# Zero experts moved to ScalarE, routing of the next segment replanned, and a new order of work at the kernel's start and end

### Which function is being tuned?

```python
def ffn(x):                                  # x is the layernorm of the residual
    logits = einsum('btd,ed->bte', x, gate_w) + expert_bias      # 12 experts
    topk_logits, topk_idx = top_k(logits, 2)
    w = softmax(topk_logits) spread over the 12 experts
    h = silu(einsum('btd,efd->btef', x, w1))                     # 8 experts, 256 wide
    y = einsum('btef,edf->bted', h, w2)
    return einsum('bte,bted->btd', w[..., :8], y) + sum(w[..., 8:], -1)[..., None] * x

x = x + 0.5 * ffn(layernorm(x))
x = x + attention(layernorm(x))              # 16 heads of 8, a banded prior added to the scores
x = x + 0.5 * ffn(layernorm(x))
```

### What was edited?

- Zero experts: DVE no longer adds the weighted normalised row (16 or 8 instructions per segment). It computes a scale and a bias per token (three small instructions, of 8 or 16 columns), and ACT applies them to x_all, one instruction per tile: in block 0 for the segments 0 and 1, in the attention turn behind the block that routed it for the segments 2 to 8, in block 8 for segment 9.
- Start: the bf16 high parts of the expert weights are written by ACT between its two routings, and DVE takes both low parts behind the second routing. The scatter of segment 1 is paced by block 0. The clears of the larger buffers and two input loads are issued in the attention turns -1 and 1.
- Blocks: moments and roots come in halves of 8 tiles. The routing of the next segment follows a plan: rows normalised in the groups 3, 4, 6, 7 (before 6 to 9), slots in group 16 (before 18).
- End: the last 8 gathers of segment 7 (of 4 tiles) are issued while segment 9 is routed, ahead of the scatter of segment 9, not beside block 9.

```diff
+    def plan(nxt):
+        if not nxt:
+            return {}
+        nk = SEG[nxt][1] // 4
+        f = 7 + nk if nk == 4 else 8
+        at = {"stats": (0, 1, 2, 3)[:nk], "moments": (1, 3)[:nk // 2], "norm": (3, 4, 6, 7)[:nk],
+              "turn": (5, 6, 8, 9)[:nk], "gate": (6, 7, 9, 10)[:nk],
+              "first": (f,), "second": (f + 1,), "ranks": (f + 3,), "weigh": (f + 3,), "weights": (f + 3,),
+              "bases": (f + 4,), "slots": (f + 5,)}
...
 # sync
-            load_x(3)
-            clear(sizes[1], 0)
-            load_x(4)
-            clear(sizes[1], 1)
...
+                if b == -1:
+                    clear(sizes[1], 0)
+                    load_x(3)
+                if b == 1:
+                    clear(sizes[1], 1)
+                    load_x(4)
...
 # tensor, experts(q, nxt)
-                for g in range(max(ng + 2, 18 if nk else 0)):
+                for g in range(ng + 2):
...
 # scalar
+            def add_zero_expert(q, t):
+                wait(act, R["zero_ready"], q + 1)
+                xt = tile_cols(SEG[q][0] + t)
+                act.activation(xt, xt, ACT.Identity, bias=z_bias[:, q % 2, t:t + 1],
+                               scale=z_scale[:, q % 2, t:t + 1]).then_inc(R["zero_added"], 1)
...
             route(0)
+            act.wait_ge(w1_in, 16)
+            act.activation(wv4[:, :, 0:256], w1_f, ACT.Copy).then_inc(high_ready, 1)
+            act.wait_ge(w2_in, 16)
+            act.activation(wv4[:, :, 512:768], w2_f, ACT.Copy).then_inc(high_ready, 1)
             route(1)
-            experts(0)
+            experts(0, None, [(q, t) for q in range(2) for t in range(8)])
             experts(1, 2)
...
-                turn(b, b % 2)
+                turn(b, b % 2, zero=PHASES[b][1] if b in PHASES else 0)
...
-            experts(8)
+            experts(8, None, [(9, t) for t in range(8)])
...
 # gpsimd
-            def token_root(q):
-                pool.wait_ge(R["aggr_done"], q + 1)
+            def token_root(q, h):
+                pool.wait_ge(R["aggr_done"], H0[q] + h + 1)
+                half = slice(8 * h, 8 * h + 8)
...
-            scatter_rows(1, 0, 8)
+            beside_block(scatter_rows, 1, 0, 8, 0, "hi_ready", False)
             attention_constants()
...
-            token_root(9)
+            token_roots(9)
+            pool.wait_ge(R["gate_done"], K0[NSEG])
+            gather_rows(7, 12, 16)
             beside_block(scatter_rows, 9, 0, 8, 8, "hi_ready", False)
-            beside_block(gather_rows, 7, 12, 16, 9, "hi_ready", False)
             beside_block(gather_rows, 8, 0, 8, 9, "hi_ready", False)
             gather_rows(9, 0, 8)
...
 # vector, weights(q)
+                link(dve.tensor_tensor(z_gain[:, 0:nt], w_zero[:, 0:nt], rstd[:, 0:nt], ALU.mult))
+                dve.tensor_scalar(z_scale[:, q % 2, 0:nt], z_gain[:, 0:nt], 1.0, None, ALU.add)
+                dve.scalar_tensor_tensor(z_bias[:, q % 2, 0:nt], z_gain[:, 0:nt], -1.0, meanvar[:, 0:nt, 0], ALU.mult,
+                                         ALU.mult).then_inc(R["zero_ready"], 1)
...
-            def add_zero_experts(q, k):
-                for t in range(4 * k, 4 * k + 4):
-                    xt = tile_cols(SEG[q][0] + t)
-                    i = dve.scalar_tensor_tensor(xt, xn[:, t, :], w_zero[:, t:t + 1], xt, ALU.mult, ALU.add)
-                i.then_inc(R["zero_added"], 1)
...
             route(0)
-            first_weights()
             route(1)
-            second_weights()
+            low_weights()
             experts(0)
```

More of the change, by code:

```diff
@@ L84, in build @@
     K0 = through(n // 4 for _, n in SEG)
+    H0 = through(n // 8 for _, n in SEG)
     PHASES = {4: (2, 3), 7: (3, 4), 12: (4, 5), 18: (5, 6), 25: (6, 7), 29: (7, 8)}
@@ L92, in build @@
             ADDS[first + i] = (q, 4 * i, 4 * i + 4)
+    def plan(nxt):
[7 more added lines that the diff above has]
+              "bases": (f + 4,), "slots": (f + 5,)}
+        plans = {}
+        for what, groups_at in at.items():
+            for i, g in enumerate(groups_at):
+                plans.setdefault(g, []).append((what, i))
+        return plans
     def landed(q):
@@ L158, in build @@
         w_zero = sb("w_zero", [P, TS])
+        z_gain = sb("z_gain", [P, TS])
+        z_scale = sb("z_scale", [P, 2, TS])
+        z_bias = sb("z_bias", [P, 2, TS])
         n_shift = sb("n_shift", [P, FE])
@@ L238, in build @@
             sem("attn_pool_ready"))
+        high_ready = sem("high_ready")
         waits_met = sem("waits_met")
@@ L244, in build @@
             "step gap_ready tanh_ready weights_ready chosen_ready ranked_done ranks_read "
-            "owners_ready slots_ready zero_added").split()}
+            "owners_ready slots_ready zero_ready zero_added").split()}
         C = {n: sem(f"c_{n}") for n in (
@@ L472, in experts @@
                 ng = groups[q]
-                nk = SEG[nxt][1] // 4 if nxt else 0
+                at = plan(nxt)
                 pe.wait_ge(R["owners_ready"], q + 1)
-                for g in range(max(ng + 2, 18 if nk else 0)):
+                for g in range(ng + 2):
                     if g == 0:
@@ L483, in experts @@
                         down(q, g - 2, held.pop(g - 2))
[L484 to L489, removed]
+                    for what, i in at.get(g, ()):
+                        if what == "turn":
+                            turn_tokens(nxt, i)
+                        if what == "gate":
+                            gate_logits(nxt, i)
+                        if what == "ranks":
+                            count_ranks(nxt)
             def banks_left(b):
@@ L755, in take_y, with experts @@
                                ACT.Copy).then_inc(C["y_ready"], 1)
-            def experts(q, nxt=None):
+            def experts(q, nxt=None, zero=()):
                 ng = groups[q]
-                nk = SEG[nxt][1] // 4 if nxt else 0
-                for g in range(max(ng + 2, 17 if nk else 0)):
+                at = plan(nxt)
+                for g in range(ng + 2):
                     if g < ng:
                         silu(q, g)
+                    if 4 <= g:
+                        for i in zero[2 * (g - 4):2 * (g - 4) + 2]:
+                            add_zero_expert(*i)
                     if 2 <= g < ng + 2:
                         take_y(q, g - 2)
[L765 to L768, removed]
+                    for what, i in at.get(g, ()):
+                        if what == "turn":
+                            token_cols(nxt, i)
+                        if what == "weigh":
+                            weigh(nxt)
+            wv4 = w_all[:].rearrange("p (e c) -> p e c", c=WE)
             route(0)
+            act.wait_ge(w1_in, 16)
+            act.activation(wv4[:, :, 0:256], w1_f, ACT.Copy).then_inc(high_ready, 1)
+            act.wait_ge(w2_in, 16)
+            act.activation(wv4[:, :, 512:768], w2_f, ACT.Copy).then_inc(high_ready, 1)
             route(1)
-            experts(0)
+            experts(0, None, [(q, t) for q in range(2) for t in range(8)])
             experts(1, 2)
@@ L791, in high_part, with turn @@
                 i.then_inc(A["kq_hi_ready"], 1)
-            def turn(b, par, ahead=True, main=True, behind=True):
+            def turn(b, par, ahead=True, main=True, behind=True, zero=0):
                 for s in range(8):
@@ L811, in turn @@
                                            ACT.Exp).then_inc(A["exp_done"], 1)
+                    if zero:
+                        for c in range(SEG[zero][1] // 8):
+                            add_zero_expert(zero, s * (SEG[zero][1] // 8) + c)
                     if s == 2 and b + 2 < NBATCH:
@@ L822, in _ @@
             high_part(0)
-            turn(-1, 1, main=False, behind=False)
+            turn(-1, 1, main=False, behind=False, zero=2)
             turn(0, 0, behind=False)
@@ L851, in _, with token_roots @@
             pool.memset(q_in[:], 0.0).then_inc(pool_set, 1)
-            def token_root(q):
-                pool.wait_ge(R["aggr_done"], q + 1)
-                nt = SEG[q][1]
-                pool.tensor_scalar(var_eps[:, 0:nt], meanvar[:, 0:nt, 1], EPS, 1.0, ALU.add,
+            def token_root(q, h):
+                pool.wait_ge(R["aggr_done"], H0[q] + h + 1)
+                half = slice(8 * h, 8 * h + 8)
+                pool.tensor_scalar(var_eps[:, half], meanvar[:, half, 1], EPS, 1.0, ALU.add,
                                    ALU.mult).then_inc(R["eps_added"], 1)
-                pool.wait_ge(R["eps_added"], q + 1)
-                pool.tensor_tensor(rstd[:, 0:nt], var_eps[:, 0:nt], neg_half[:, 0:nt],
+                pool.wait_ge(R["eps_added"], H0[q] + h + 1)
+                pool.tensor_tensor(rstd[:, half], var_eps[:, half], neg_half[:, half],
                                    ALU.pow).then_inc(R["rstd_done"], 1)
+            def token_roots(q):
+                for h in range(SEG[q][1] // 8):
+                    token_root(q, h)
             def pace(paced, c):
```

(62 more changed lines are left out.)

### What does the profiler show before the change?

How to read it: one execution, slowest core, us unless ns; L and a number is a source line. 1 busy time by engine, 2 the same in 40 slices (tenths; PEclk the granted TensorE clock), 3 DMA queues, 4 the chain that set the end, 5 groups by cost and what they waited for, 6 DMA issues and landing times.

```text
span 1261.4 us, 37446 instructions
## 1 busy us (share of the span) xinstructions
PE 960.4 (76%) x13558; PEld 639.6 (51%) x13558; DVE 926.0 (73%) x2505; ACT 666.8 (53%) x1356; POOL 621.1 (49%) x685
## 2 busy tenths in 40 slices
PE   1288168978978789888888888989888978885740
PEld 1267134566547545574444764545764556444630
DVE  5757568867866888788888688888788866847442
ACT  0166025566556655765555665555665567443640
POOL 2766137710755455255452454455345546742455
PEclk9999569999988999999999899999899999875885
DMA  8366912243227311372112642113541167241663
GB/s 246 83 141 134 278 55 71 66 116 93 70 74 151 94 55 55 87 156 75 51 54 65 133 109 60 54 57 77 124 107 52 56 151 162 66 93 34 138 154 77
DMA packets 248880, 125.29 MB, mean 99 GB/s; under 512 B 124384, under 2 KB 238925, under 8 KB 248448
## 3 DMA queue, kind: packets, MB, share of 16 engines
q1 hardware_dynamic: 232320, 94.01, 29.4%
q0 software_dynamic: 16384, 28.89, 9.7%
HBM read 36.25 MB, written 65.31 MB: 81 GB/s over the span
## 4 chain that ended last, share of the span: by engine, by line
PE 36%; DVE 33%; issue 12%; POOL 6%; DMA 4%; ACT 4%; SPq 4%; DVEq 0%; POOLq 0%; ACTq 0%
DVE row_max L1283 12%; PE banks L576 7%; PE banks L605 5%; PE banks L543 4%; POOL big L891 4%; DVE h_lo L1175 3%; PE banks L408 3%; PE banks L551 2%; DVE x_all L1143 2%; POOL rstd L859 2%; PE banks L449 2%; DMA yg<-y_rows 2%; PE banks L399 2%; DVE x_all L1166 2%; PE banks L451 2%
## 5 line engine op out<-in xcount | busy, mean ns | idle before, releaser
L810 ACT ACTIVATE probs<-banks 128x512 f32<-128x512 f32 x512 | 277.9, 594 | 262.3 <-PE banks L576 252.9
L891 POOL DMA_INDIRECT big<-yg,slots x256 | 257.2, 1005 | 294.5 <-ACT y_rows L754 139.3
L1283 DVE TENSOR_REDUCE row_max<-banks 128x2 f32<-128x512 f32 x512 | 329.3, 686 | 65.2 <-PE banks L576 64.6
L877 POOL DMA_INDIRECT xg<-xs,slots x256 | 258.3, 1009 | 217.0 <-PE banks L576 129.1
L1175 DVE TENSOR_TENSOR h_lo<-h_f,h_hi 128x512 bf16<-128x512 f32 x198 | 135.1, 687 | 110.8 <-ACT h_hi L748 107.2
L464 PE MATMUL banks<-w_all,h_hi 128*128 x792 | 156.9, 227 | 47.2 <-DVE h_lo L1175 34.8
L543 PE MATMUL banks<-k_op,q_in 32*128 32x256 bf16 x1024 | 154.1, 283 | 48.6 <-DVE row_max L1283 34.6
L605 PE MATMUL banks<-probs,v_op 128*32 128x256 f32 x2048 | 188.2, 390 | 1.0 <-ACT probs L810 0.6
L576 PE MATMUL banks<-band_parts,thirds 96*32 96x296 bf16 (+2 forms) x4096 | 177.8, 282 | 0.0
L551 PE MATMUL banks<-q_op,k_op 32*128 32x256 bf16 x1024 | 147.7, 282 | 26.7 <-issue 23.8
L746 ACT ACTIVATE h_f<-banks 128x512 f32<-128x512 f32 x198 | 118.5, 599 | 81.8 <-PE banks L451 80.2
(11 more groups left out here) (170 smaller groups left out, 1644.4 us busy)
## 6 DMA issues: line engine op xcount, KB each, us to landing
yg<-y_rows SPq DMA_DIRECT2D x198, 128.0 KB
k_op<-kq_kept SPq DMA_DIRECT2D x96, 64.0 KB
q_in<-kq_kept SPq DMA_DIRECT2D x96, 64.0 KB
xg<-zeros SPq DMA_DIRECT2D x2, 2944.0 KB, 14.1
xg<-xs,slots POOLq DMA_INDIRECT x256
big<-yg,slots POOLq DMA_INDIRECT x256, 2.7
kq_kept<-kq_hi SPq DMA_DIRECT2D x32, 128.0 KB
kq_kept<-kq_lo SPq DMA_DIRECT2D x32, 128.0 KB
```

Source lines behind the costliest of these rows:

```text
L810: act.activation(probs[:, q % 2, u % 4, :], banks[:, ST[(16 * b + u) % 3], :], ACT.Exp).then_inc(A["exp_done"], 1)
L877: pool.indirect_dma_start(xg[q], bass.IndirectOffsetOnAxis(slots[:, q % 4, c, t:t + 1], 0), xs[:, q % 2, t, :], None, bounds_check=groups[ ...
L891: pool.indirect_dma_start(y_back[:, i, c, :], None, yg[q], bass.IndirectOffsetOnAxis(slots[:, q % 4, c, t:t + 1], 0)).then_inc(gathered[i] ...
L1283: dve.tensor_reduce(row_max[:, gp, :, qt, j], banks[:, MX[v % 2], :].rearrange("p (k c) -> p k c", k=2), AX.X, ALU.max).then_inc(A["max_do ...
```

### How long did it take before?

| | before |
|---|---|
| median of 3 runs | 1266.52 us (1263.11 to 1267.81) |
| the profiled execution | 1263.55 us, span 1261.4 us |
| mean granted TensorE clock | 0.91 |
| PE busy | 960.4 us (76%) |
| DVE busy | 926.0 us (73%) |
| ACT busy | 666.8 us (53%) |
| POOL busy | 621.1 us (49%) |
| chain that ended last | PE 36%, DVE 33%, issue 12%, POOL 6%, DMA 4%, ACT 4%, SPq 4% |

### Did it help?

Run time went down by 3.8%.

Over 10 executions each, the changed kernel takes 1216.68 us (median, 1212.44 to 1227.19) against 1266.55 us (1262.69 to 1271.62) before: a ratio of 0.9621, 95% interval 0.959 to 0.9652, or 49.9 us less. The forecast was 1237 us with a range from 1219 us. The direction was right, the gain was two thirds larger than forecast (49.9 against 30 us), and the time fell out of the range.

The account below looks back on a forecast made before the run. The prediction saw three places with different limits: DVE's serial routing at the start, DVE only part of the time in the blocks, POOL's gathers at the end. Sum: -5 + 3 - 20 + 4 - 12 = -30 us, so 1237 us, range 1219 to 1254.

Parts of the forecast that it names:

- The start: 5 us less, of which block 0 gives back 3: Before block 0: shorter DVE work between two routings saves 5 us; ACT's 16 adds and the paced scatter return about 3.
- The 5.6 us between the two routings: DVE before block 0: zero-expert adds 2.10, first cast 1.32, unnamed 2.16 covering the first subtraction; about 0.5 us replaces them.
- the 20 us that it took for DVE's adds (29.3 us) and waits for the root (17.5 us): Blocks with a routing: most root waiting and about a third of the adds count, 20 us of the 47.
- The charge of 4 us for ACT: Attention turn after each block: ACT's adds fit mostly into idle time; delayed exponentials cost 4 us.
- The end: 12 us less: Behind block 9's last store: only segment 9's 16 gathers remain, 20 us from 1222, ending at 1242 instead of 1253.6.
- ACT's adds in block 8 eat the gain: Block 8: ACT's zero-expert adds give back what the routing of segment 9 gains; no separate size given.
- The way to the other side: Every block: DVE crowds at group 3, PE starves, adds delay exponentials, gathers wait for stores: 1275 us; slower has chance 0.05.

### Why was the prediction right in its direction and too small in its size?

The measured 49.9 us have no single cause. Four parts of the change each carry some, and the largest that was shown to act alone is the order of the gathers at the end. With the order of the last 8 gathers of segment 7 moved alone, the kernel before took 1246.4 us in place of about 1264 us; put back into the changed kernel it took 1231.6 us in place of 1216.7 us. With the clears put back the changed kernel took 1233.4 us, with the old plan of the blocks 1234.5 us, with the zero-expert adds back on DVE 1222.3 us. The four differences sum to 55 us, more than the 49.9 us: clears, adds and plan share one wait at the attention's start.

The forecast was 30 us less, 1237 us. The step that failed was to give the moved clears no term. In the changed kernel they are worth 16 us at the attention's start (77.2 us with them moved, 93.6 us with them put back). With the clears put back the kernel came near the forecast: a ratio of 0.9781 to the kernel before, or 1239 us. Some luck is in that nearness: in its trace the end gained 6 us more than forecast, and the attention's start lost 3.6 us.

- **The start: 5 us less, of which block 0 gives back 3.** The balance of 2 us was near in size (0.2 us measured at the end of block 1), the parts were not. The first matmul of block 0 started at 58.83 in place of 61.02 us, 2.2 us earlier, not 5, and by the end of block 1 2.0 us of it were lost again. What took them is open: with the adds back on DVE block 1 ended no earlier (126.6 against 125.5 us), so ACT's adds in block 0 are not shown to be it. The 5.6 us between the two routings were removed from DVE, but the root of segment 1 on POOL came only 1.3 us earlier (35.37 against 36.62 us): POOL had four scatters of segment 0 to issue ahead of it, as before. The chain of waits of the changed kernel, window 28 to 45 us, shows the second and the fourth in front of the root:

```profile
31.45 1.00 POOL xg L924
...
34.04 0.98 POOL xg L924
...
35.37 1.68 POOL rstd L902
```

- **The start of the attention: no term for the clears. This is the step that failed.** The prediction credited nothing for moving two clears of 2944 KB out from ahead of the attention's first store in SP's queue. They had held that store until 151.86 us; it went at 140.53 us in the changed kernel, and the attention's first update of x_all came 13.0 us earlier. Two things ended there nearly together. In the changed kernel, with the old plan, with the adds on DVE, and with the clears moved alone, the store follows the end of the first a_xn (the attention's normalised rows, by POOL) by 5.1 us each time (135.4, 138.5, 140.3 and 142.4 us). Before, a_xn ended at 143.3 us, so the store could have gone at 148.4 us and waited 3.5 us for the queue. Hence the clears moved alone brought the store only 4.4 us forward. And DVE's shorter routing without the moved clears brought nothing: with the clears put back into the changed kernel a_xn ended at 134.87 us, the store went at 155.11 us, and the stage took 93.6 us against 90.0 before. Together the two took 12.8 us off the stage. With the clears out of the way DVE's work decides there: putting its adds back costs 6.0 us and putting the old plan back 5.3 us. These the prediction had among the 20 us that it took for DVE's adds (29.3 us) and waits for the root (17.5 us), and it did not say that the clears would cover them.
- **The blocks: 20 us less, with 4 us back for ACT's adds in the attention.** The six intervals of the attention with the blocks 2 to 7 gave 15.0 us. The plan of the blocks carries most of it: 13.1 us return with the old plan, and the four kernels with the new one (430.7 to 438.4 us) and the four with the old one (445.6 to 459.0 us) do not overlap. The wait for the root came back with the old plan (3.6 to 20.0 us), but whether it or the later rows and slots cost the time was not separated. A share of the adds is not shown there: 5.9 us, in an execution slower than its median, where kernels with equal blocks differ by 5 us and more. The charge of 4 us for ACT did not appear: the rest of the attention takes 474.4 us with ACT's adds and 473.9 us with them on DVE, and the eight kernels measured range from 468.4 to 474.4 us there.
- **The end: 12 us less.** Right in mechanism, sized too small: 18.4 us. As forecast, only the 16 gathers of segment 9 are left behind block 9's last store. The row before was 34 gathers and 1.26 us a step, not 35 and 1.24 us, which hardly moves the sum. The prediction put the first gather of segment 9 at 1222 us, 7.3 us behind block 9's last h_lo (1214.66 us). In the changed kernel it starts 4.3 us behind it (1189.83 against 1185.57 us), 2.7 us behind the issue of the last store, which is 3 us less. The routing of segment 9 was 1.8 us shorter and the blocks 8 and 9 together 1.2 us shorter, where the prediction let ACT's adds in block 8 eat the gain.
- **The way to the other side**, DVE's work crowding at group 3 and starving PE, did not occur: from its first h_lo to the attention's next row_max block 2 was 6.3 us shorter (53.6 to 47.3 us).

Summed by place, the forecast was -2 for the start, -16 for blocks and attention and -12 for the end. The traces show -0.2, -25.9 (12.8 at the attention's start, 13.1 in the rest of it) and -18.4 us, which is the 44.6 us by which the two profiled executions differ; the medians differ by 5 us more, which the two traces cannot place.

### What carries over to other kernels?

List every engine's queue for what a change moves, the issuing queue of plain DMAs too: a large transfer at the head of an in-order queue costs whatever the next short one waits, and it looks like no engine's busy time. Where two waits end within a few microseconds of each other, price them together, because each alone is worth only the distance to the other (4 to 5 us here against 16 for the same edit). At a serial end count the instructions left on the last engine at the moment its input is ready: their number times one step gave the length of the last row (16 gathers at 1.25 us, from 1189.83 to 1209.96 us). When that input is ready has to be found too. And where a chain names an engine as the releaser, check in the program what the instruction waits for: here it named combine, where by the program only the landing of the last store was left to wait for.

### What did the runs show of the hardware?

- The issue of an 8 KB store right behind a clear of 2944 KB held SP's queue for 8.8 to 10.3 us, six times in the three kernels that issue both clears ahead of the attention. No run issued it without a clear in front. In the changed kernel it still takes 7.45 and 7.50 us, at 159.35 and 206.22 us, but there no stage is longer for it: the attention's first two intervals between updates of x_all take 20.0 and 18.4 us, and 19.8 and 18.4 us with the clears put back ahead of the attention.
- The ACT instruction that adds the zero experts for one tile took 504 ns in the mean, against 347 ns for DVE's add. The row of the changed kernel, ACT's groups by shape:

```profile
L769 ACT ACTIVATE x_all<-x_all,z_bias,z_scale 128x128 f32<-128x128 f32 x128 | 56.6, 504 | 0.0
```

The Trainium skill, page "ScalarE: Activation LUTs", section "What ACT_TABLE_LOAD costs", gives about 280 ns plus 0.833 ns per element with a pointer for the bias and some 93 ns more for each further pointer operand. With bias and scale as pointers that is an estimate of 480 ns by that page, and the measured median of 492 ns agrees.
- A root of 8 columns on POOL took 1.64 to 2.27 us and one of 16 columns 2.91 to 3.42 us (over all eight kernels). By the medians two halves cost 3.3 us against 2.9 us, and the first half is done 1.3 us earlier.
